# Attention scores: eleven of sixteen units from split parts, another order on VectorE, and transfers moved between engines

## The edit

- Scores: units 0, 6, 7, 8 and 9 of each 16 stay whole; the eleven others come from fp32r parts. The parts of keys have two buffers and are made on ScalarE three units ahead; those of queries are made for up to four heads at once, four units ahead, with GpSimd making the low part.
- VectorE masks a unit before it takes the reciprocal of the unit before, and writes one element ahead of each mask. ScalarE's order of stages changes, and VectorE copies half of the last heads.
- Values are loaded page by page by SyncE; GpSimd's index work and gathers go.
- Weights of the last phase are loaded raw in one piece each during the first phase; constants and the first rows of x for the last phase are made ready in the attention phase. The wait for the last stores of the first phase moves to where the second sequence's loads begin.
- The first projection takes its weights chunk by chunk.
- In the last phase the gate and up halves are each smoothed, reduced, rounded, clipped and turned by themselves; the adapter's product comes before the up product; the folded tiles are read without a copy.

```diff
@@ projections_phase
+                order = [(i, k) for i in range(3) for k in range(KT)] if u else [(i, k) for k in range(KT) for i in range(3)]
+                for i, k in order:
+                    if u == 0 and i == 0:
+                        pe.wait_ge(w_lo_made, k + 1)
...
-            for g in range(BANKS):
-                sp.wait_ge(stored[g], stores_before(STEPS + g))
+            sp.wait_ge(raw_loaded, RAW_LOADS * 16)
             sp.wait_ge(first_loaded, (2 * NPP + 4) * 16)
@@ attention_phase
+        SPLITS, KEYS_AHEAD, QUERIES_AHEAD = 2, 3, 4
+        WHOLE = (0, 6, 7, 8, 9)
-        k_hi = sb("k_hi", [P, KEYS], F32R)
-        k_lo = sb("k_lo", [P, KEYS], F32R)
-        q_hi = sb("q_hi", [P, P], F32R)
-        q_lo = sb("q_lo", [P, P], F32R)
+        k_hi = sb("k_hi", [P, SPLITS, KEYS], F32R)
+        k_lo = sb("k_lo", [P, SPLITS, KEYS], F32R)
+        q_hi = sb("q_hi", [P, 2, OG, P], F32R)
+        q_lo = sb("q_lo", [P, 2, OG, P], F32R)
+        split_units = [unit for unit in range(PAIR) if unit not in WHOLE]
         def is_split(unit):
-            return unit % 2 == 1
+            return unit % PAIR in split_units
...
+                if isinstance(tile, int) and (tile, unit) == (0, HK):
+                    for g in range(BANKS):
+                        sp.wait_ge(keep["stored"][g], 16 * (ROPED // BANKS * BPT + (STEPS - ROPED) // BANKS))
...
+            def load_values(tile, unit):
+                if unit % HK or first_sequence(tile, unit):
+                    return
+                par = unit // HK % 2
+                b = seq_of(tile, unit)
+                sp.reg_load(regs, keep["pages"][0:1, bass.ds(b * NPP, NPP)])
+                wait(sp, pv_done, unit_count(tile, unit) - HK)
+                for j in range(NPP):
+                    page = sp.snap(regs[j], min_val=0, max_val=PAGES - 1)
+                    sp.dma_start(v_seq[par][j % 4 * PSIZE:(j % 4 + 1) * PSIZE, j // 4, :],
+                                 io["v_cache"][bass.ds(page, 1), :, :, :].rearrange("a t h d -> (a t) (h d)")).then_inc(v_loaded[par], 16)
...
-                for c in range(CH):
-                    nc.gpsimd.indirect_dma_start(v_seq[par][:, c, :], None, values,
-                                                 bass.IndirectOffsetOnAxis(rows_now[:, at, c:c + 1], 0)).then_inc(v_loaded[par], 16)
...
                 dve.wait_ge(scores_done, n + 1)
+                nc.vector.memset(tick[:, :], 0.0)
...
-            pipeline(dve, TILES, UNITS, [(await_scores, HK), (invert, HK + 1), (mask_and_max, HK), (normalise, HK + 1), (low_keys, HK - 2), (scale_weights, 0), (low_weights, 0)], peeled=2)
+            pipeline(dve, TILES, UNITS, [(await_scores, HK), (mask_and_max, HK), (invert, HK + 1), (low_keys, HK - 2), (normalise, HK + 1), (scale_weights, 0), (low_weights, 0), (make_constants, 0), (keep_last_outs, HK + 4)])
...
-                wait(act, scores_done, unit_count(tile, unit) - 1)
+                wait(act, scores_done, unit_count(tile, splits_ago(unit, SPLITS)) + 1)
...
-            pipeline(act, TILES, UNITS, [(keep_folded, HK + 8), (high_keys, HK - 2), (keep_turned, HK + 3), (exponentials, HK), (high_weights, 0), (await_parts, 0)] + [(keep_outs(bank), HK + 4 + bank) for bank in range(OG)],
-                     peeled=2)
+            pipeline(act, TILES, UNITS, [(keep_folded, HK + 8), (keep_turned, HK + 3)] + [(keep_outs(bank), HK + 4 + bank) for bank in range(OG)]
+                     + [(exponentials, HK), (high_keys, HK - KEYS_AHEAD), (high_queries, HK - QUERIES_AHEAD), (high_weights, 0)])
@@ layer_two_phase
-            in_order([(add_ffn, 0), (wide_high, 1), (down, 4), (wide_low, 1), (turn_quant, 2), (turn_x, 0), (gate_or_up(0), 2),
-                      (turn_hidden, 1), (gate_or_up(1), 2), (lora_out, 1), (turn_inter, 3)])
+            in_order([(add_ffn, 0), (wide_high, 1), (down, 4), (wide_low, 1), (turn_quant(0), 2), (turn_x, 0), (gate_or_up(0), 2),
+                      (turn_quant(1), 2), (turn_hidden, 1), (lora_out, 1), (gate_or_up(1), 2), (turn_inter, 3)])
...
-                (smooth_for_gate, 2), (smooth_for_up, 2), (make_silu, 3), (peak_x, 2), (scale_x, 2), (times_up, 3), (rate_x, 2), (bias_logits, 1), (await_logits, 1),
-                (clip_inter, 3), (take_best, 1), (await_best, 1), (make_x1, 0), (find_best, 1), (clip_quant, 2), (cast_best, 1), (smooth_inter, 3),
+                (smooth_for_gate, 2), (peak_x(0), 2), (scale_x(0), 2), (rate_x(0), 2), (smooth_for_up, 2), (peak_x(1), 2), (scale_x(1), 2), (rate_x(1), 2),
+                (make_silu, 3), (bias_logits, 1), (await_logits, 1), (times_up, 3), (take_best, 1), (clip_quant(0), 2), (await_best, 1), (clip_inter, 3),
+                (find_best, 1), (clip_quant(1), 2), (cast_best, 1), (make_x1, 0), (smooth_inter, 3),
```

More of the change, by code:

```diff
@@ L185, in projections_phase @@
         wo_summed = sem("p_wo_summed")
-        stored = [sem(f"p_stored{i}") for i in range(BANKS)]
+        stored = keep["stored"]
+        zero_made = sem("p_zero_made")
+        eps_made = sem("p_eps_made")
+        raw_loaded = sem("p_raw_loaded")
         first_loaded = sem("p_first_loaded")
@@ L312, in project @@
                     pe.wait_ge(crossed_made, u - ROPED + 1 - BANKS)
[L313 to L316, removed]
+                three = ((x_hi, lo), (x_lo, hi), (x_hi, hi))
+                order = [(i, k) for i in range(3) for k in range(KT)] if u else [(i, k) for k in range(KT) for i in range(3)]
+                for i, k in order:
+                    if u == 0 and i == 0:
+                        pe.wait_ge(w_lo_made, k + 1)
+                    ins = nc.tensor.matmul(proj[u % BANKS][:, :], three[i][0][:, t, k, :], three[i][1][:, k, :],
+                                           start=((i, k) == order[0]), stop=((i, k) == order[-1]))
                 ins.then_inc(proj_done, 1)
@@ L393, in take_root @@
                     return
+                if r == 0:
+                    act.wait_ge(eps_made, 1)
                 act.wait_ge(summed, r + 1)
@@ L691, in attention_phase @@
         v_new_loaded = [sem(f"a_v_new_loaded{i}") for i in range(BPT)]
+        q_loaded = [sem(f"a_q_loaded{i}") for i in range(2)]
         k_hi_made = sem("a_k_hi_made")
@@ L708, in attention_phase @@
         folded_kept = sem("a_folded_kept")
-        w_loaded = [sem(f"a_w_loaded{i}") for i in range(2)]
+        experts_counted = sem("a_experts_counted")
+        lang_loaded = sem("a_lang_loaded")
+        constant_step = sem("a_constant_step")
+        x_loaded = sem("a_x_loaded")
         scales_loaded = sem("a_scales_loaded")
@@ L737, in part_at @@
         def part_at(tile, unit, behind):
-            if not isinstance(tile, int):
+            if not isinstance(tile, int) or tile:
                 return None
-            after = tile * UNITS + unit - FIRST_PART - behind
-            return after // PART_EVERY if after >= 0 and after % PART_EVERY == 0 and after // PART_EVERY < len(parts) else None
-        K_LOADS = NPP + 3
+            i, odd = divmod(unit - HK - behind, 2)
+            return i if not odd and 0 <= i < len(parts) else None
+        K_LOADS = NPP + 2
         def unit_count(tile, unit):
@@ L756, in first_sequence, with split_slot, splits_ago, group_heads @@
             return isinstance(tile, int) and tile * UNITS + unit == 0
+        split_units = [unit for unit in range(PAIR) if unit not in WHOLE]
         def is_split(unit):
-            return unit % 2 == 1
+            return unit % PAIR in split_units
         def split_count(tile, unit):
-            return tile * (UNITS // 2) + unit // 2
+            return tile * (UNITS // PAIR) * len(split_units) + unit // PAIR * len(split_units) + split_units.index(unit % PAIR)
+        def split_slot(unit):
+            return split_count(0, unit) % SPLITS
+        def splits_ago(unit, k):
+            at = split_count(0, unit) - k
+            return at // len(split_units) * PAIR + split_units[at % len(split_units)]
+        def group_heads(unit):
+            ours = [u for u in range(unit, unit + OG) if is_split(u)]
+            return ours[0] % OG, ours[-1] % OG + 1
         def group_count(tile, unit):
@@ L771, in seq_of, with last_visit, heads_of @@
             return tile * BPT + unit // HK
+        def last_visit(tile, unit):
+            return isinstance(tile, int) and tile == TILES and unit == -1
+        def heads_of(bank, b, half):
+            dst = heads[:, :, :, b * SEQ:(b + 1) * SEQ].rearrange("p (n i) j t -> p n i j t", i=OG)[:, :, bank]
+            return dst, outs[:, bank, half * 2 * P:(half + 1) * 2 * P].rearrange("p (n j t) -> p n j t", n=HK // OG, j=REP)
         def pair_count(tile, unit):
@@ L816, in load_weights @@
             def load_weights(tile, unit):
[L817 to L824, removed]
@@ L825, in load_weights @@
-                if i is not None and i < len(rows):
-                    dst, name, loaded = rows[i]
```

(86 more changed lines are left out.)

358 lines of the change are left out of this document (179 added, 179 removed).

## What the kernel has to compute

```python
q = rope(rmsnorm(x @ Wq.T)); k = rope(rmsnorm(x @ Wk.T)); v = x @ Wv.T
k_all = concat([k_cache[table], k]); v_all = concat([v_cache[table], v])
probs = softmax(where(valid, q @ k_all.T * SCALE, -1e30))
x = x + ((probs @ v_all) @ Wo.T) @ ternary
y = (x @ W.T + 2 * lora(x, top2(x @ Wr.T + bias))).astype(bfloat16)
qg, sg = quant(y * inv_gate); qu, su = quant(y * inv_up)      # per row: max, scale, round, clip
inter = clip(silu(qg @ w_gate.T * sg) * (qu @ w_up.T * su))
x = x + dequant(quant(inter * inv_inter) @ w_down.T)
```

## The kernel as it stood

| what | value |
|---|---|
| time, median of 3 runs (lowest to highest) | 2108.64 us (2108.36 to 2112.09) |
| the profiled execution's own time, its span | 2105.82 us, 2104.0 us |
| TensorE matmul busy | 2031.8 us (97%) |
| VectorE busy, ScalarE busy | 1507.5 us (72%), 1524.7 us (72%) |
| GpSimd busy | 817.9 us (39%) |
| granted TensorE clock, mean | 0.991 |
| first score, last tile's projected copy | 625.99 us, 1897.08 us from the span's start |
| transfers: keys and others by hardware queues, values by the software queue | 293.08 MB, 132.14 MB |

### Profiler output for the unedited kernel

One profiled execution on the slowest core, in us unless ns is written; L12 is line 12 of the kernel. 1 busy time (PEld: TensorE's weight loads), 2 busy tenths in 40 slices (PEclk: granted clock), 3 DMA queues, 4 the chain that ended last, 5 costly groups with the idle time before them and its releaser, 6 DMA issues. The chain is left out here.

```text
span 2104.0 us, 50124 instructions
## 1 busy us (share of the span) xinstructions
PE 2031.8 (97%) x14864; PEld 1813.3 (86%) x14864; DVE 1507.5 (72%) x4195; ACT 1524.7 (72%) x3858; POOL 817.9 (39%) x1084
## 2 busy tenths in 40 slices
PE   7999999999989999999999999999999999998897
PEld 5888888888868899999999999999999999986775
DVE  2578777777757777777776777776776776765876
ACT  4378888888877787787787787787787787773443
POOL 0066776766753333343333333343333333320000
PEclk9999999999999999999999999999999999999998
DMA  6744443333468878888888888888888888840111
GB/s 177 191 139 123 126 114 102 104 106 104 110 182 292 304 251 268 285 259 264 284 266 257 279 268 258 285 270 253 283 269 262 270 277 261 262 141 26 51 51 36
DMA packets 344660, 426.62 MB, mean 203 GB/s; under 512 B 32049, under 2 KB 279729, under 8 KB 344562
## 3 DMA queue, kind: packets, MB, share of 16 engines
q1 hardware_dynamic: 307312, 293.08, 46.5%
q0 software_dynamic: 36288, 132.14, 18.3%
q10 hardware_dynamic: 962, 0.25, 0.1%
HBM read 370.68 MB, written 54.67 MB: 202 GB/s over the span
## 5 line engine op out<-in xcount | busy, mean ns | idle before, releaser
L1064 PE MATMUL outs<-probs_t,v_seq 128*128 128x128 f32 x4096 | 548.8, 277 | 0.4 <-ACT heads L1003 0.4
L1064 PEld LDWEIGHTS outs<-probs_t,v_seq 128*128 128x128 f32 x4096 | 497.3, 192 | 10.9 <-ACT heads L1003 5.9
L863 POOL TENSOR_TENSOR q_lo<-q_seq,q_hi 128x128 fp32r<-128x128 f32 x256 | 167.9, 656 | 687.8 <-ACT q_hi L956 686.5
L963 ACT ACTIVATE probs_t<-cached_t 128x512 f32<-128x512 f32 x512 | 302.0, 590 | 159.6 <-PE cached_t L1045 159.2
L944 ACT ACTIVATE probs<-scored,top 128x544 f32<-128x544 f32 x512 | 382.4, 747 | 8.2 <-DVE top L888 7.9
L888 DVE CUSTOM_DVE_ANT_0 scored<-scores,mask_rows 128x544 f32<-128x544 f32 x512 | 361.3, 706 | 0.0
L1045 PE MATMUL cached_t<-ident,probs 128*128 128x128 f32 x2048 | 308.3, 273 | 1.1 <-ACT probs_t L963 1.1
L855 POOL DMA_INDIRECT v_seq<-in_v_cache,rows_now x252 | 258.0, 1024 | 81.7 <-issue 81.7
L1035 PE MATMUL scores<-k_seq,q_seq 128*128 128x288 f32 (+1 forms) x1024 | 282.8, 399 | 4.9 <-PEq L105 4.0
L894 DVE RECIPROCAL inverse<-total 128x1 f32<-128x1 f32 x512 | 83.7, 163 | 275.8 <-PE scores L1031 202.7
L1045 PEld LDWEIGHTS cached_t<-ident,probs 128*128 128x128 f32 x2048 | 246.0, 141 | 30.0 <-issue 4.2
(11 more groups left out here) (173 smaller groups left out, 3503.4 us busy)
## 6 DMA issues: line engine op xcount, KB each, us to landing
k_seq<-in_k_turned SPq DMA_DIRECT2D x1024, 128.0 KB, 2.6
q_kept<-staged SPq DMA_DIRECT2D x128, 256.0 KB, 2.3
q_seq<-q_kept SPq DMA_DIRECT2D x64, 512.0 KB, 5.7
mask_rows<-mask_rows_kept SPq DMA_DIRECT2D x64, 272.0 KB, 4.3
v_seq<-in_w_turned SPq DMA_DIRECT2D x48, 256.0 KB, 3.6
v_kept<-staged SPq DMA_DIRECT2D x128, 64.0 KB, 2.4
v_seq<-in_wo_turned SPq DMA_DIRECT2D x16, 512.0 KB, 4.0
k_kept<-staged SPq DMA_DIRECT2D x32, 256.0 KB, 2.3
```

Of the source, the lines that this page charges most:

```text
L963: nc.scalar.activation(probs_t[:, unit % 2, 0:CH, :], cached_t[:, :, :], ACT.Copy).then_inc(cached_kept, 1)
L1064: ins = nc.tensor.matmul(outs[:, i, quad * P:(quad + 1) * P], v_seq[par][:, c, h * D:(h + 1) * D], probs_t[:, unit % 2, c, :], start=(c == ...
```

## On the chip

New time over old: 1.072, so slower.

The changed kernel takes 2261.91 us (median of 4 runs, 2261.56 to 2264.63), the kernel before 2110.36 us (median of 4 runs on the same chip, 2108.36 to 2113.37). The ratio is 1.072, with a 95% interval of 1.0701 to 1.0738: 151.6 us slower. The profiled execution of the changed kernel took 2264.63 us, and its span is 2262.8 us.

What follows compares the result with a forecast made beforehand. The prediction took TensorE to set the pace in attention, running almost without gaps. Savings of 8 + 8 + 9 + 14 = 39 us gave 2070 us, with a range of 2040 to 2100 us.

Steps and rivals of the forecast that it cites:

- the values' move from GpSimd to SyncE: Attention: value loads leave GpSimd for SyncE; the bytes stay, so nothing was counted for it.
- The split units: Attention scores: 3 more of 16 units made from fp32r parts, 96 of 512, about 0.08 us each, 8 us less.
- fewer small waits: Attention: waits around copies of heads and projection, about 2 us in each of 16 tiles, partly go; 8 us less.
- The strongest rival: Attention: VectorE overloaded by splits, masks 0.2 us late in 352 units, 70 us lost, 2148 us; chance of slower 0.11.
- The seams: Earlier attention start, chunked first projection, rows and constants prepared before the last stage: 9 us less at three seams together.
- The last stage: Per-tile loop of 11.27 us shortened by separate gate and up halves and earlier adapter product: 0.9 us for each of 16 tiles, 14 us.

## Review

### Why the prediction was wrong

The forecast was 2070 us, 39 us faster than before; the kernel became 151.6 us slower.

**The step that failed** is the sentence on the values' move from GpSimd to SyncE: the bytes stay, so nothing was counted for it. The move cost 166.6 us: with the gathers by GpSimd put back and all else of the change kept, the kernel takes 2095.31 us and not 2261.91. With that one move made in the kernel before, and nothing else, it takes 2260.49 us. The main cause of the outcome is the time that SyncE needs to issue the transfers of one sequence: 36 of them, 21.2 us and once a tile 25.4, 22.25 us on average, against about 19.6 us that TensorE needs. GpSimd's four gathers per sequence became sixteen page loads by SyncE, and the keys of the next sequence stand behind them in the same program, so TensorE waits for keys. SyncE's cycle accounts for the whole loss: (22.25 - 19.6) x 64 sequences is 170 us. Bytes and packets are not the cause: with the values of a sequence in one transfer of the same bytes by the same engine, from fixed pages, the kernel takes 2091.84 us; with sixteen transfers from fixed pages, so without the reads of the page numbers but with as many packets, 2156.97 us. So the page numbers alone cost 105 of the 166.6 us: without them the 1.2 us before the first value load are gone, and sixteen issues take 7.38 us and not 7.96.

The Trainium skill says under "DMA: Bandwidth & Descriptors", section "Issuing engines are not separate DMA queues", that starting transfers from several engines saves only the sequencer's time, "which is usually small relative to the DMA itself". For one page the trace agrees, with 0.50 us to issue and 2.9 us to land. But landings overlap here and issues don't, so the issues of 32 page loads alone take 16 of the 19.6 us there are.

The profile of before had the numbers for it. SyncE waited 472.0 us in 62 waits for a buffer to come free, 7.6 us for each sequence. The sixteen key loads, of the same size, took 8.19 us to issue. Sixteen more fill more than the whole pause, before any reading of page numbers. By these numbers alone, 0.6 us over, for 64 sequences, is a loss of about 38 us; with the 1.2 us that stand before the first value load after the change, 1.8 us over, or 115 us. What remains up to the measured 166.6 us is not split up: the pause itself is smaller once TensorE is faster (445.2 us in 62 waits with the gathers put back, 7.2 us each), and the queue stands still for 4.9 us at each turn of the loop. The pause was taken for free and never set against what was to be put into it.

**The split units** were said to save 0.08 us each, 8 us in all, and fewer small waits 8 more. The first was under-sized and the sum over-sized. From one unit's transposes to the next unit's, a split unit takes 2.07 us and a whole one 2.25, so 0.18 us: besides the score, the product with values ahead of it gets shorter. For 96 units that is 17 us; with the gathers put back, attention as a whole gained only 9.6 us. Masks that came late took a part of the rest, as the next paragraph shows; what the small waits gave by themselves was not measured.

**The strongest rival** said that VectorE, at 893 ns for a split, would make masks 0.2 us late in 352 units, 70 us lost and 2148 us in all. The side was right, but that is not what made the kernel slower: the same split units run in 2095.31 us once the gathers are put back. Late masks are there in that kernel, only far fewer. These are TensorE's waits for a mask before a split score in attention, first in the kernel before, then with the gathers put back (us in total, times, longest):

```profile
PE scores L1031 <- DVE top L888: 6.0, 9, 2.3
PE scores L1141 <- DVE top L980: 16.1, 34, 0.7
```

That is 10 us more, about two waits in each tile of 32 units, and not 0.2 us in every split unit: VectorE's part of the keys fell to 750 ns on average, and where a mask comes late, VectorE and GpSimd have held each other up (last section). A rival on the right side of the outcome is no evidence for its reason.

**The seams**, where one phase passes into the next, were to give 9 us: attention's first score earlier, and rows and constants made ready before the last stage. With the gathers put back they gave 3.9 + 3.7 = 7.6 us: right, a little too large.

**The last stage** was to give 14 us, 0.9 us for each of 16 tiles, because halves handled by themselves shorten the loop. It lost 6.4 us with the gathers put back, 7.9 us in the changed kernel: the period for a tile rose from 11.27 to 11.82 us. The reason is read in the trace of the changed kernel; no run took it apart. One peak reduction of 1.20 us became two of 0.69; scales, rates and clips are also two; and VectorE waits for ScalarE's second rounding before the second clip:

```profile
2150.89 0.80 ACT L1482 ACTIVATE smooth<-smooth,magic,x_rate 128x512 f32<-128x512 f32 x1
2151.73 0.43 DVE L1612 TENSOR_SCALAR quant<-smooth 128x512 f32<-128x512 f32 x1 [0.58 <-ACT smooth L1482]
...
2155.02 0.69 ACT L1473 ACTIVATE quant_t<-up_turned,minus_magic 128x512 fp32r<-128x512 f32 x1 [0.85 <-PE up_turned L1393]
2155.60 0.27 ACT L1456 ACTIVATE hidden_t<-gate_turned 128x128 f32<-128x128 f32 x1
2155.92 0.81 PE L1381 MATMUL wide<-lora_b,hidden_t 128*128 128x324 f32 x2 [0.90 <-ACT hidden_t L1456]
```

From the start of the copy of the adapted x to the end of the gated hidden sum, 8.0 us became 9.0 (2145.27 to 2154.27). From there to the next such copy, where the adapter's product now comes first, 3.25 us became 2.82, and even there ScalarE copies the up half ahead of the small hidden copy that TensorE waits for. The net is +0.55 us a tile. The forecast priced the shorter part; it named VectorE's added small operations and gave them no price.

### What to carry to other kernels

Before transfers are moved to another engine, add up that engine's issues over one period, with the length that the trace shows for an issue of that kind and with what fetches its addresses, and set the sum against that engine's own wait per period and not against its busy share; the engine with the longest sum sets the period even if it computes nothing. Transfers that go out in order on one engine make the next stage's loads wait behind this stage's, so the wait shows up at another tensor than the one moved. A change that splits an operation into two halves to pipeline them pays for each fixed part twice, and that belongs in the sum.

### What the runs showed of the hardware that was not expected

**A loop turn costs an issuing engine microseconds.** In the changed kernel 4.9 us pass on SyncE's queue between the last value load of a tile (ended 1227.60) and the next query load (1232.46), against 0.2 to 0.3 us inside the tile; with the values' pages fixed, the cycle with the turn in it is 4.7 us longer than the others. One of the two queues that carry instructions moved 137 packets in the whole changed kernel, 120 with fixed pages, 55 before and 49 with the values in one transfer, so more code is fetched where the loop's body issues more. That fits code fetching as the reason; no run took it apart.

**VectorE and GpSimd hold each other up for a whole operation.** VectorE's part of the keys takes 0.70 us by itself and 1.80 us when GpSimd's part of the queries starts at the same time. From the timeline of the changed kernel:

```profile
1224.64 1.29 POOL L914 TENSOR_TENSOR q_lo<-q_seq,q_hi 128x512 fp32r<-128x512 f32 x1 [9.65 <-ACT q_hi L1037]
1224.71 1.80 DVE L969 TENSOR_TENSOR k_lo<-k_seq,k_hi 128x544 fp32r<-128x544 f32 x1
...
1227.95 0.37 PE L1111 MATMUL scores<-k_lo,q_hi 128*128 128x288 f32 x1 [0.49 <-DVE top L950]
...
1229.71 0.70 DVE L969 TENSOR_TENSOR k_lo<-k_seq,k_hi 128x544 fp32r<-128x544 f32 x1
```

1.80 us is 1.22 left of GpSimd's operation and then 0.58 of its own. The row of TensorE after it waits for VectorE. Of the 352, 13 took 1.8 us and 4 about 1.1, nearly one in a tile. With the gathers put back, a unit so hit took 2.92 us from transposes to transposes (1235.69 to 1238.61), another of its kind 2.34 (1216.71 to 1219.05). There the second late mask of a tile comes the other way round: GpSimd's part (from 1197.44) took 1.86 us and not 1.29, beside VectorE's part of the keys at its usual 0.70, and VectorE's next operation took 1.26 us and not 0.23. The kernel before has the same in small, and oftener:

```profile
1208.52 0.72 POOL L863 TENSOR_TENSOR q_lo<-q_seq,q_hi 128x128 fp32r<-128x128 f32 x1 [3.45 <-ACT q_hi L956]
1208.84 0.98 DVE L908 TENSOR_TENSOR k_lo<-k_seq,k_hi 128x544 fp32r<-128x544 f32 x1
```

Here 0.40 us are left of GpSimd's operation, and 0.98 is 0.40 and again 0.58. 172 of the 256 took 0.98 us before. So the 893 ns that the forecast took for VectorE's price of a split were mostly such hits; the change makes the queries' parts in 128 larger pieces and not 256, and the mean fell to 750 ns. The Trainium skill, "SBUF — State Buffer", section "🔬 SBUF: two separate sides", says that the two engines' shared port pair is an exclusive lock, held for the whole instruction. The trace agrees, with 1.80 us beside 0.70.

**After two of its waits TensorE was slow for some microseconds more.** After TensorE stood idle for 1.93 us (up to 1237.10) and 3.56 us (up to 1245.99), the granted clock was lower for some microseconds, between the two levels of 1.2 and 2.4 GHz on average. Two stretches of the changed kernel (length; busy time and instructions of PE, PEld, DVE, ACT, POOL; the granted clock; the share of the DMA engines; GB/s):

```profile
1246.00:1250.90 4.90, 4.82 (x22) 4.34 (x23) 3.16 (x10) 3.60 (x8) 0.00 (x0) 0.65 0.87 224
1251.00:1256.00 5.00, 5.00 (x44) 4.97 (x43) 4.79 (x16) 4.58 (x11) 0.99 (x1) 1.00 1.03 230
```

In the first, at 0.65 of full speed, TensorE is busy throughout with 22 matmuls; in the second, at full speed, it does 44. The kernel before shows 1.00 in both. Since attention's time per sequence equals SyncE's cycle, this can't have cost much here; it is why TensorE's busy time can't be taken as its work when it has waited.
